# First expert products of a mixture layer as three 16-bit half products instead of one fp32 product

**Trace summary.** The page is one execution under the profiler, slowest core; times in us unless marked ns, Lnnn a source line. Parts: engine busy times, 40 slices in busy tenths (PEclk is TensorE's granted clock), DMA queues, the critical chain, the costliest instruction groups (busy, mean ns, idle before and its releaser), DMA issues.

```text
span 150.8 us, 2529 instructions; the slowest of 8 cores (149.3 to 150.8 us)
## 1 busy us (share of the span) xinstructions
PE 101.5 (67%) x857; PEld 74.7 (50%) x857; DVE 110.5 (73%) x367; ACT 73.9 (49%) x180; POOL 20.0 (13%) x41
## 2 busy tenths in 40 slices
PE   0147735699999999992997889761190285538952
PEld 0125314457999999971455668550040273324441
DVE  1757898799075497997488999976859955566782
ACT  3478543156996675245799999830120021405330
POOL 7240010030000000001035334401000001010000
PEclk9999999999999999998579999998555559555699
DMA  4899999980000000000000000000000000000001
GB/s 84 171 285 275 324 332 288 339 312 20 0 0 0 4 0 0 0 2 0 4 0 0 4 0 4 2 4 0 0 0 2 0 0 0 0 0 4 0 0 35
DMA packets 3280, 9.42 MB, mean 62 GB/s; under 512 B 500, under 2 KB 1140, under 8 KB 3268
## 3 DMA queue, kind: packets, MB, share of 16 engines
q1 hardware_dynamic: 3268, 9.26, 20.8%
HBM read 9.13 MB, written 0.13 MB: 61 GB/s over the span
## 4 chain that ended last, share of the span: by engine, by line
DVE 42%; PE 31%; issue 11%; ACT 9%; DMA 2%; POOL 2%; POOLq 0%; SPq 0%; DVEq 0%; ACTq 0%
PE bank L1222 8%; PE bank L1230 6%; DVE experts L977 5%; PE bank L1120 5%; PE bank L1106 4%; DVE experts L973 3%; PE bank L1108 3%; PE bank L1107 3%; DMA ctx_turned<-ctx_turned_dram 2%; DVE experts L983 2%; DVE experts L701 2%; POOL rstd L504 2%; DVE x L965 2%; DVE normed L809 1%; ACT experts L638 1%
## 5 line engine op out<-in xcount | busy, mean ns | idle before, releaser
L1120 PE MATMUL bank<-identity,normed 128*128 128x128 f32 x14 | 4.6, 401 | 20.2 <-DVE normed L809 14.1
L504 POOL TENSOR_TENSOR rstd<-var_eps,minus_half 128x2 f32<-128x2 f32 x8 | 5.6, 696 | 90.1 <-DVE var_eps L790 55.9
L531 ACT ACTIVATE experts<-bank 128x256 f16<-128x256 f32 (+3 forms) x24 | 9.5, 405 | 15.6 <-PE bank L1120 14.1
L825 DVE TENSOR_TENSOR weights_lo<-weights_stage,weights_hi 128x512 f16<-128x512 f32 (+4 forms) x17 | 9.9, 600 | 9.6 <-ACT weights_hi L540 9.4
L619 ACT ACTIVATE hidden<-bank,vectors 128x256 f32<-128x256 f32 x32 | 13.0, 479 | 7.0 <-PE bank L1222 6.8
L1230 PE MATMUL bank<-experts,hidden 128*128 128x128 f32 x128 | 16.4, 279 | 0.0
L1230 PEld LDWEIGHTS bank<-experts,hidden 128*128 128x128 f32 x128 | 16.1, 192 | 0.5
L1120 PE MATMUL bank<-identity,experts 128*128 128x128 f32 x36 | 8.1, 335 | 11.1 <-DVE experts L732 6.6
L1222 PE MATMUL bank<-qT_affine,experts 128*128 128x256 f32 x64 | 15.4, 386 | 0.0
L1120 PEld LDWEIGHTS bank<-identity,normed 128*128 128x128 f32 x14 | 2.3, 164 | 22.7 <-DVE normed L809 9.8
L531 ACT ACTIVATE qT_hi<-bank 128x128 f16<-128x128 f32 x10 | 2.6, 278 | 20.6 <-PE bank L1120 20.6
(11 more groups left out here) (270 smaller groups left out, 302.0 us busy)
## 6 DMA issues: line engine op xcount, KB each, us to landing
experts<-experts_dram SPq DMA_DIRECT2D x8, 512.0 KB, 13.8
weights_stage<-weights_dram SPq DMA_DIRECT2D x2, 640.0 KB, 19.8
weights_stage<-weights_dram SPq DMA_DIRECT2D x2, 512.0 KB, 7.7
weights_stage<-weights_dram SPq DMA_DIRECT2D x1, 580.0 KB, 20.4
fp_weight_rows<-fp_rows_dram SPq DMA_DIRECT2D x1, 576.0 KB, 18.4
weights_stage<-weights_dram SPq DMA_DIRECT2D x1, 424.0 KB, 5.6
weights_stage<-weights_dram SPq DMA_DIRECT2D x1, 320.0 KB, 19.3
bias_rows<-bias_rows_dram SPq DMA_DIRECT2D x1, 131.2 KB
```

What stands on the lines that cost most here:

```text
L531: a.activation(dst, v, ACT.Copy, scale=scale).then_inc(EV[signal], 1)
L825: V.tensor_tensor(WL[:, c:c + n], STAGE[:, c:c + n], WH[:, c:c + n], ALU.subtract).then_inc(piece_low_dve, 1)
L1120: i = nc.tensor.transpose(b[0:rows, n * P:(n + 1) * P], src, IDENT[:, :])
```

**Old kernel.**

- device time, median of 3 runs: 152.46 us (152.38 to 157.53)
- the profiled execution's own time: 152.59 us
- span of its slowest core: 150.8 us
- busy PE / DVE / ACT / POOL: 101.5 / 110.5 / 73.9 / 20.0 us
- first expert products (L1222), PE busy: 15.4 us
- second expert products (L1230), PE busy: 16.4 us
- the stretch 40 to 60 us: PE / DVE / ACT / POOL busy: 20.0 / 13.0 / 14.8 / 0.0 us
- the stretch 60 to 65 us: PE / DVE / ACT / POOL busy: 5.0 / 5.0 / 0.8 / 0.0 us

**Computes.**

```python
def _L1_ffn_ref(x, Wg, W1, b1, W2, b2):
    xt = x.reshape(-1, HIDDEN)                       # 256 x 128 for a core
    logits = xt @ Wg.T
    topk_logits, topk_idx = jax.lax.top_k(logits, TOP_K)   # 2 of 8
    w = jax.nn.softmax(topk_logits, axis=-1)
    gates = jnp.zeros((T, N_EXPERTS), xt.dtype).at[rows, topk_idx].add(w)
    h = jnp.einsum('th,ehi->tei', xt, W1) + b1       # W1: 8 x 128 x 512
    h = jax.nn.gelu(h, approximate=False)
    o = jnp.einsum('tei,eih->teh', h, W2) + b2       # W2: 8 x 512 x 128
    y = jnp.einsum('te,teh->th', gates, o)
    return y.reshape(orig_shape)

x = x + jnp.tanh(g_ffn[1]) * _L1_ffn_ref(_layernorm(x), L1_ffn_Wg, L1_ffn_W1, L1_ffn_b1, L1_ffn_W2, L1_ffn_b2)
```

**Modification.** The first matrices of the experts get fp16 halves of their own (16 KB more per partition in all). A new step `w1` per expert has ACT write the high half of 128x512 and POOL the low half. It stands in ORDER for expert 0 ahead of `lora`, for expert 1 ahead of the norm `a1`, for expert 2 ahead of `route 1`, and for expert e + 3 between `h` and `o` of expert e. The step `h` now calls `product`, and waits for the low half of its expert. The turned tokens of `f1` come as halves too (ACT high, DVE low) instead of as one fp32 tile, and the logits of layer 1 are made from halves. The second products stay fp32.

```diff
@@ order_of_steps
-    o += [("logits0", 0), ("base_x", 0), ("piece", 5), ("piece_low", 5), ("route", "0"), ("lora_scale", 0)] + both("lora") + both("base0")
-    o += [("k", 1)] + both("add_base0") + [("norm", "a1"), ("k_low", 1), ("k", 2), ("norm_end", "a1")]
+    o += [("logits0", 0), ("base_x", 0), ("piece", 5), ("piece_low", 5), ("route", "0"), ("lora_scale", 0), ("w1", 0)] + both("lora") + both("base0")
+    o += [("k", 1)] + both("add_base0") + [("w1", 1), ("norm", "a1"), ("k_low", 1), ("k", 2), ("norm_end", "a1")]
     o += [("norm", "f1"), ("k_low", 2), ("k", 3), ("norm_end", "f1"), ("v", 0), ("v", 1)] + turn("f1")
-    o += [("k_low", 3), ("v_low", 0), ("logits1", 0), ("v_low", 1), ("route", "1"), ("h", 0), ("h", 1), ("h", 2)]
+    o += [("k_low", 3), ("v_low", 0), ("logits1", 0), ("v_low", 1), ("w1", 2), ("route", "1"), ("h", 0), ("h", 1), ("h", 2)]
...
     for e in range(E):
-        o += [("h", u) for u in (2 * e + 3, 2 * e + 4) if u < NU] + [("o", e)] + fill[e] + weight_ops(2)
+        o += [("h", u) for u in (2 * e + 3, 2 * e + 4) if u < NU] + [("w1", e + 3)] * (e + 3 < E) + [("o", e)] + fill[e] + weight_ops(2)
@@ flamingo_core, tiles
+        W1H, W1L = sb("expert_in_hi", [P, E, I1], F16), sb("expert_in_lo", [P, E, I1], F16)
@@ gpsimd
+                if step == "w1":
+                    pool.wait_ge(EV["w1_high"], k + 1)
+                    g.tensor_tensor(W1L[:, k, :], w1(k), W1H[:, k, :], ALU.subtract).then_inc(EV["w1_low"], 1)
@@ scalar
+                if step == "w1":
+                    act.wait_ge(experts_loaded[k], 16)
+                    a.copy(W1H[:, k, :], w1(k)).then_inc(EV["w1_high"], 1)
...
-                    elif n == "f1":
-                        high(("turn", k), col(QTF, j), "qT_f1")
@@ vector
-                    elif n != "f1":
+                    else:
                         low(("turn", k), col(QTL, j), col(QTH, j), "qT_low", "qT_high", no)
@@ tensor
-                if step == "logits1":
-                    b = until_free(step, 0)
-                    pe.wait_ge(load_done[0], 16)
-                    o = AT["L1g"][0]
-                    for j in range(TT):
-                        pe.wait_ge(EV["qT_f1"], j + 1)
-                        i = mm(b[:, j * E:(j + 1) * E], col(QTF, j), STAGE[:, o:o + E], start=True, stop=True)
-                    fill(i, step, 0)
-                if step in ("logits0", "logits3"):
-                    n, w = {"logits0": ("f0", "L0g"), "logits3": ("f3", "L3r")}[step]
+                if step in ("logits0", "logits1", "logits3"):
+                    n, w = {"logits0": ("f0", "L0g"), "logits1": ("f1", "L1g"), "logits3": ("f3", "L3r")}[step]
...
                 if step == "h":
                     e = k * HU // M1
-                    pe.wait_ge(experts_loaded[e], 16)
+                    if k == 0:
+                        pe.wait_ge(EV["qT_low"], 2 * QT_STEPS.index("f1") + TT)
+                    pe.wait_ge(EV["w1_low"], e + 1)
                     b = until_free("h", k)
                     for i in range(HU):
-                        z = mm(b[:, i * T:(i + 1) * T], w1(e, (k * HU + i) % M1), QTF[:, :], start=True, stop=True)
+                        m = (k * HU + i) % M1
+                        z = product(b[:, i * T:(i + 1) * T], col(W1H[:, e, :], m), col(W1L[:, e, :], m), QTH[:, :], QTL[:, :])
                     fill(z, "h", k)
                 if step == "o":
+                    pe.wait_ge(experts_loaded[k], 16)
                     pe.wait_ge(EV["gelu"], (k + 1) * M1 // HU)
```

More of the change, by code:

```diff
@@ L109, in low_counts @@
     return piece + 1 - on_dve, on_dve
-QT_STEPS = ["a0", "f0", "a2", "f2", "a3", "f3"]
+QT_STEPS = ["a0", "f0", "f1", "a2", "f2", "a3", "f3"]
 NORMED_STEPS = ["a0", "f0", "f1", "a2", "a3", "f3"]
@@ L194, in tiles_of @@
         n, j = k
-        if n == "f1":
-            return [(("turn", k), ("qT_f1", j + 1))]
         return [(("turn", k), ("qT_low", 2 * QT_STEPS.index(n) + j + 1))]
@@ L404, in flamingo_core @@
             "constants", "rows_zeroed", "bias_high", "bias_ready", "ctxT_high", "ctxT_low", "ctx_one_high", "ctx_one_low", "kv_ready",
-            "rec_ready", "rec_copied", "gate_tanh", "normed", "ctx_normed", "nT_high", "nT_evacuated", "qT_high", "qT_low", "qT_f1",
+            "rec_ready", "rec_copied", "gate_tanh", "normed", "ctx_normed", "nT_high", "nT_evacuated", "qT_high", "qT_low", "w1_high", "w1_low",
             "tenth_ready", "leaky_ready", "square_sum", "square_eps", "square_root", "var_ready", "rstd_ready", "exp_scale", "exp0_ready", "exp0_low", "weighted", "wT_high", "wT_low", "gates0_tanh",
@@ L433, in flamingo_core, with w1 @@
         col = lambda t, n: t[:, n * P:(n + 1) * P]
-        def w1(e, m):
-            o = e * EXPERT_COLS + m * P
-            return EXPERTS[:, o:o + P]
+        def w1(e):
+            return EXPERTS[:, e * EXPERT_COLS:e * EXPERT_COLS + I1]
         def w2(e, m):
@@ L815, in _ @@
                     n, j = k
-                    no = 2 * QT_STEPS.index(n) + j + 1 if n in QT_STEPS else 0
+                    no = 2 * QT_STEPS.index(n) + j + 1
                     if n == "a2":
```

**Estimate beforehand.** VectorE was taken to end the expert stage, with TensorE also mattering. Terms of 1.9, 0.9, 0.9 and 0.6 minus 1.8 us gave 2.5 us on 152.46: forecast 155.0 us, range 152.4 to 157.6.

**Effect.** Slower: a run takes 3.4% more time than it did.

The changed kernel took 157.72 us (157.22 to 158.83, 4 runs). The kernel before took 152.74 us on the same chip, as the median of 4 runs. One of these, of 157.53 us, was a slow run and is left out of the ratio: against the other three, with a median of 152.46 us, the change takes 1.0344 times as long, 95% interval 1.027 to 1.0418. The forecast was 155.0 us, 152.4 to 157.6.

A forecast was written before the change was run, and what follows sets the result against it.

The forecast's parts named there:

- The change is slower, since VectorE and what feeds it end the expert stage, and not TensorE: Expert stage: VectorE ends it by 66.92 us, TensorE is gapless until about 60; whole change 2.5 us slower.
- 4.0 us of TensorE's time: Experts' first products: half products in place of fp32 ones save 0.5 us for each expert, 4.0 us of TensorE.
- 1.9 us for the root behind the subtraction: Norm a1: GpSimd makes its root only after expert 1's subtraction, so the chain to the expert tokens starts 1.9 us later.
- 0.9 us for the token halves ahead of routing: Before routing: the tokens' low halves on VectorE delay routing and the first Gelu by about 0.9 us.
- 0.9 us for ScalarE's casts: ScalarE gets eight casts of about 0.60 us each; they were charged 0.9 us in the sum.
- 0.6 us for VectorE beside GpSimd: Expert stage: GpSimd's subtractions of 1.16 us run beside VectorE, charged 0.6 us in the sum.
- TensorE's period shrinks from 3.73 to about 3.3 us, and only expert 3's subtraction holds products back: Expert stage: TensorE's period falls to about 3.3 us; expert 3's cast and subtraction hold back the fourth expert's products.
- 1.8 us of VectorE's idle time given back: Expert stage: VectorE's fillers start some 3.7 us late, then wait less, taking 1.8 us off the sum.
- The strongest way to the other side: VectorE's idle time absorbs the late start and 1.5 us of TensorE's saving reaches the end: 151.0 us; faster by over 2%: 0.07.

**Why the prediction missed.**

The main cause of the measured slowdown is GpSimd's eight subtractions of 128x512, which make the low halves. With them left out, and all else of the change kept, the kernel took 152.05 us, 0.9945 of the kernel before; with them it took 157.72 us, 1.0344. So they cost 6.1 us of 153, and in three ways:

- GpSimd holds VectorE. A VectorE operation with both operands in SBUF that came while a subtraction was under way ended only behind it, and so did a tensor_scalar with a single one. This cost 0.86 us in the first routing, whose gates went from 0.17 to 1.03 us, and 1.45 us at the end of the expert stage, where VectorE works without a gap. The expert stage is the stretch from VectorE's first split of later layers' weights behind the second routing to the last expert's output.
- GpSimd's queue is in order, so the root of a norm came 1.78 us late behind the subtraction for expert 1; with that one subtraction moved behind the norms, the second routing came 1.76 us earlier.
- From expert 3 on, TensorE's first products wait for the subtraction, 0.06 us behind whose end they start. TensorE's period for an expert is 3.26 us without the subtractions and 3.56 with them, after 4.48 the first time, against 3.73 in the kernel before. This took the last point at which VectorE waits for ScalarE 1.8 us further from the second routing.

That the subtractions are the cause is shown by leaving them out; the sizes of the three ways are read from the traces and come to 5.9 us together. Inside the stage the first and the third are not separated by a run: none with the new products and GpSimd's subtractions has one without the other.

Point by point:

- *The change is slower, since VectorE and what feeds it end the expert stage, and not TensorE.* Right in direction: 4.0 us of TensorE's time were forecast to be saved, and the products themselves save about 3.5 us (four hidden blocks in 1.34 us instead of 1.78, eight times), and still the stage of VectorE came out 0.68 us longer.
- *1.9 us for the root behind the subtraction.* Right: 1.78 us from the variance to the update of x, 1.35 before and 3.13 after.
- *0.9 us for the token halves ahead of routing.* Right: 1.02 us, from the normed tokens to the routing, 2.31 before and 3.33 after.
- *0.9 us for ScalarE's casts.* Too much: 0.51 us between the second routing and VectorE's first split of later weights, and with products and casts but no subtraction the kernel took 152.05 us against 151.82 us with the products alone.
- *0.6 us for VectorE beside GpSimd.* This is the step that failed first. VectorE's work in the stage grew from 20.00 to 22.99 us, and against the run without subtractions (19.81 us) by 3.2 us; 0.86 us more were lost in the first routing, ahead of the stage, where no contention had been counted at all. The term should have been about 4 us, of which 2.3 us (0.86 and 1.45) lay on the path to the end; the rest fell where VectorE still had to wait for ScalarE. Five of the eight subtractions met VectorE in the stage, and each stopped it for 0.54 to 0.97 us in the timeline, where the forecast had taken 0.12 us on average.
- *TensorE's period shrinks from 3.73 to about 3.3 us, and only expert 3's subtraction holds products back.* This failed too: all five subtractions in the stage held the products, and the period came out at 3.56 us. The 3.26 us that the forecast had in mind appeared only where the products did not wait for GpSimd.
- *1.8 us of VectorE's idle time given back.* Somewhat more, 2.3 us (4.42 to 2.10). With neither cast nor subtraction in the kernel, TensorE's saving shortened the stage by 2.3 us (24.42 to 22.16); with both, the slower period kept VectorE's waits at 2.1 us although its operations had grown by 3.2 us.

With the cast and the subtraction added to the kernel before, its fp32 products kept and the halves read by nothing, it took 157.2 us: there the losses lie ahead of the stage, and the stage itself is no longer than before (24.2 us), as its period stays at 3.73 us and leaves room for the stretched operations.

With the measured sizes the sum is 1.78 + 0.86 + 1.02 + 0.51 + 0.68 (3.0 stretched less 2.3 idle) = 4.9 us, against 5.3 us between the medians (157.72 less 152.46) and 2.5 us forecast; another 0.2 us lies behind the last expert. The strongest way to the other side, that 1.5 us of TensorE's saving reach the end, was near what the products do by themselves: with no split at all, and other halves of the same shape read in its place, the kernel took 151.82 us, 0.992 of the kernel before.

The rule of the Trainium skill that fits is in "SBUF — State Buffer", section "Who interferes with whom": VectorE with two SBUF inputs, or in a two-port mode, and GpSimd reading SBUF exclude each other for a whole instruction. The traces agree in both directions: a VectorE operation of 0.17 us took 1.03 us, and a GpSimd one of 1.16 us took 3.26 us when it came among such operations of VectorE. With GpSimd's work cut into four instructions the same gates waited less, 0.31 us.

What stays open: after the stage, the attention of layer 2 took 0.2 to 0.4 us longer in most of the changed kernels, with or without subtractions (35.83 us before, 36.20 after, 36.04 without subtractions); the cause is not known.

**What to carry to other kernels.**

An idle GpSimd is no free helper for a VectorE that sets the end: before moving an elementwise operation on SBUF there, list what VectorE runs beside it, and charge VectorE up to the whole GpSimd instruction for each overlap (1.16 us here, against 0.61 us for doing it itself); operations of VectorE with a PSUM operand went on undisturbed (1.28 us for two, as before). Look also at what stands behind the new work in GpSimd's own queue, since a root of 0.69 us on 2 columns can be what a whole chain waits for. Ask as well who waits for the result: work that goes in between a cast and the products that need it can become part of the period, even if the engine that does it is idle for most of the time (3.56 us for an expert here instead of 3.26). And when a faster step frees TensorE, ask what its successors were waiting for: here 2.3 us of the saving shortened the expert stage as long as nothing was split, and the subtractions took 3.2 us back.

**What the runs showed of the hardware that was not expected.**

- The exclusion costs GpSimd too. A subtraction of 128x512 took 1.16 us in most places, but 3.26 us, from 59.56, when VectorE was on such operations first, in the kernel that splits the matrices and keeps the fp32 products; the same subtraction took 3.26 or 3.27 us on all eight cores. Four of 128x128 took 1.58 us together where VectorE read PSUM or waited, and 2.09 to 2.48 us in the expert stage. So cutting each of GpSimd's subtractions into four did not help: the time went to 162.0 us.
- An operation of VectorE with almost no work is hit as hard as a long one: 24 columns took 1.14 us instead of 0.17, 384 columns 1.45 instead of 0.54.
- On the core that the timelines of the changed kernel show, TensorE was granted the lower of its two clock levels for most of the first products, and on none of the other seven cores (1.00 there). It had stood idle for 2.71 us until 37.37, where the others had stood idle for 2.3 us or less; between 39.21 and 42.4 its 256-column matmuls followed each other 0.21 us apart, from 42.71 on 0.11 us apart, and the granted clock was 0.50 from 40 to 42 us and 0.74 over the stretch 40 to 45 us. It cost nothing in the stage: the ten Gelus from 42.28 us on, behind routing, took 3.75 us without a gap, as before (3.76), and the stage of this core is as long as that of the others.
